# A recommendation network on one core: early stages in another order, and the dense part of the first layer made ahead for tiles 1 to 3

### Which function is being tuned?

```python
dense_out = mlp(dense, bW, bb)                    # 512 x 13 -> 512 -> 256 -> 128, relu after each layer
sparse_embeds = emb_tables[arange(26)[None, :], sparse]      # 512 x 26 rows of 128 floats
features = concatenate([dense_out[:, None, :], sparse_embeds], axis=1)      # 512 x 27 x 128
inter = einsum('bnd,bmd->bnm', features, features)
concat = concatenate([dense_out, inter[:, triu_i, triu_j]], axis=-1)        # 128 + 351 columns
out = mlp(concat, tW, tb)                         # -> 1024 -> 1024 -> 512 -> 256 -> 1, relu after each
```

### What does the change do?

The list of early stages is rearranged: the second layer of the bottom network is made in halves, as soon as the parts of the first are there, and the splits of the weights stand between its steps. The dense block of layer 0 is multiplied for tiles 1 to 3 ahead of tile 0's first product with X (stage ZD), and its result is kept in SBUF (zD) and added where Z was a plain copy. FT has one buffer in place of two, and the ring of gathered rows 19 slots in place of 20. The biases of the top layers (`wide`, 1 MB) are loaded after the moves of sets 0 and 1. From set 3 on, for the second set of a tile, two of the five small moves into X are issued by ScalarE (LM). Only set 1 has its gram in two parts. In the last tile the last bias comes in by a matmul with a row of ones and the last product is made in three parts.

```diff
-SPLIT = (1, 3)
-RING = 20
-FTBUFS = 2
+SPLIT = (1,)
+RING = 19
...
-    order = [("BT",), ("B0", 0), ("B0", 1), ("B0", 2), ("B0", 3), *cast(0, 1), ("B1", 0), *w(0), *cast(2, 3),
-             ("B1", 1), *w(1), *cast(4), ("F", 0, 0), ("B2",), *w(2), ("D0", 0), ("D0", 1), ("F", 0, 1), *cast(5), *w(3),
-             ("DS",), *w(4), ("F", 0, 2), *cast(6), ("F", 0, 3), *w(5), *gram("G", 0), *cast(7), ("EL", 0), ("EX", 0, 0),
-             ("EX", 0, 1), ("F", 1, 0), *cast(8), *w(6), ("F", 1, 1), ("X", 0), *w(7), *cast(9), *gram("GL", 1), ("EL", 1),
-             *cast(10), *w(8), ("M", 0, 0, 0, 0, 1), ("F", 1, 2), *w(9), ("F", 1, 3), ("M", 0, 0, 1, 0, 1),
-             *gram("GH", 1), ("EX", 1, 0), ("EX", 1, 1), ("X", 1), *cast(11), *w(10),
-             *cast(12, 13)]
+    order = [("BT",), ("B0", 0), ("B0", 1), ("B0", 2), ("B0", 3), ("B1", 0, 0, 2), *cast(0), *w(0), ("B1", 0, 2, 4),
+             *cast(1, 2), *w(1), ("G2", 0), ("B1", 1, 0, 2), *w(2), *cast(3), ("B1", 1, 2, 4), *w(3),
+             *cast(4), ("G2", 1), ("F", 0, 0), *w(4), ("B2", 0, 1), *cast(5), ("F", 0, 1), *w(5), ("B2", 1, 2), *cast(6), ("BD",),
+             ("D0", 0), *w(6), ("F", 0, 2), ("DS",), *cast(7), *w(7), ("F", 0, 3), *cast(8), *w(8), *gram("G", 0),
+             *cast(9, 10), ("EL", 0), ("F", 1, 0), ("EX", 0, 0), ("EX", 0, 1), *w(9), ("D0", 1), ("F", 1, 1),
+             *w(10), *cast(11), *gram("GL", 1), ("EL", 1), *w(11), *zd(1, 0), ("F", 1, 2), *zd(2, 0), ("F", 1, 3),
+             ("X", 0), *zd(1, 1), *gram("GH", 1), *cast(12), ("EX", 1, 0), ("EX", 1, 1), *zd(3, 0),
+             ("M", 0, 0, 0, 0, 1), ("M", 0, 0, 1, 0, 1), ("X", 1), *zd(2, 1), *zd(3, 1), *cast(13)]
...
-            order += m(1, 0, 4, 8) + z(1, 0) + f(1, 2) + f(1, 3) + m(1, 1, 4, 5) + turn(1, 0) + lo(1, 0) + e("X", 0)
-            order += m(1, 1, 5, 6) + grams("G", 1) + m(1, 1, 6, 8) + e("EL", 1) + z(1, 1) + m(2, 0, 0, 1) + e("EX", 1, 0)
-            order += turn(1, 1) + m(2, 0, 1, 4) + lo(1, 1) + e("EX", 1, 1)
...
-            order += m(2, 0, 4, 8) + e("X", 1) + z(2, 0) + [("M", k + 1, 0, 0, 0, 1)]
+            order += m(1, 0, 4, 8) + z(1, 0) + m(1, 1, 4, 6) + turn(1, 0) + e("X", 0) + lo(1, 0) + f(1, 2)
+            order += m(1, 1, 6, 7) + f(1, 3) + m(1, 1, 7, 8) + z(1, 1) + g("G", 1) + m(2, 0, 0, 1) + e("EL", 1) + turn(1, 1)
+            order += lo(1, 1) + e("LM", 1) + m(2, 0, 1, 4) + e("EX", 1, 0) + e("EX", 1, 1) + m(2, 0, 4, 8)
+            order += ([("F", 2 * k + 4, 0), ("F", 2 * k + 4, 1)] if k + 2 < TILES else []) + e("X", 1) + z(2, 0)
...
+def first_kt(k, layer):
+    return 1 if layer == 0 and k > 0 else 0
...
-        FT = sb("FT", [P, FTBUFS, SUB, FEATURES], F32)
+        FT = sb("FT", [P, SUB, FEATURES], F32)
+        zD = sb("zD", [P, TILES - 1, 2, BANK], F32)
...
+                for q in range(SP_MOVES if s in SHARED else 4):
+                    move_rows(sp, s, q)
...
-            sp.dma_start(wide[:, :], wide_row.partition_broadcast(P)).then_inc(wide_loaded, 16)
...
             for s in range(SUBS):
                 move_low(s)
+                if s == 1:
+                    sp.dma_start(wide[:, :], wide_row.partition_broadcast(P)).then_inc(wide_loaded, 16)
...
+                elif s[0] == "ZD":
+                    _, k, n = s
+                    pe.wait_ge(d_split, 1)
+                    pe.wait_ge(w_lo_made, 2)
+                    ps, full = t_bank(s)
+                    at = slice(BANK * n, BANK * n + BANK)
+                    hi, lo = Dhi[:, P * k:P * k + P], Dlo[:, P * k:P * k + P]
+                    for i, (a, b) in enumerate(((hi, whi[0]), (hi, wlo[0]), (lo, whi[0]))):
+                        last = nc.tensor.matmul(ps[:, :], a, b[:, 0, at], start=(i == 0), stop=(i == 2))
+                    last.then_inc(full, 1)
...
+        def put_dense(copy, eng, s):
+            _, k, n = s
+            t_wait_full(eng, s)
+            copy(zD[:, k - 1, n, :], psT[T_JOB[s] % TBUFS][:, :]).then_inc(zd_put(s)[0], 1)
+
         def put_features(copy, eng, s):
             n = T_JOB[s]
-            if s[1] >= FTBUFS:
-                eng.wait_ge(g_full, high_gram(s[1] - FTBUFS)[1])
+            if s[1] >= 1:
+                eng.wait_ge(g_full, high_gram(s[1] - 1)[1])
...
-                    if layer == 0:
+                    if layer == 0 and k == 0:
                         nc.vector.tensor_copy(z_of(k, layer, n), src).then_inc(z_put, 1)
+                    elif layer == 0:
+                        dve.wait_ge(*zd_put(("ZD", k, n)))
+                        nc.vector.tensor_tensor(z_of(k, layer, n), src, zD[:, k - 1, n, :], ALU.add).then_inc(z_put, 1)
...
+                    if layer == 2 and t >= 2:
+                        act.wait_ge(t_full[T_JOB["ZD", 3, 1] % TBUFS], T_JOB["ZD", 3, 1] // TBUFS + 1)
                     nc.scalar.copy(whi[layer][:, t, :], raw[layer][:, t, :]).then_inc(w_hi_made, 1)
...
+                elif s[0] == "LM":
+                    act.wait_ge(low_taken_dve, s[1] + 1)
+                    act.wait_ge(low_taken_act, s[1] + 1)
+                    for q in range(SP_MOVES, 4):
+                        move_rows(act, s[1], q)
+                    move_last(act, s[1])
```

More of the change, by code:

```diff
@@ L40 @@
 LOW_MOVES = 5
+SP_MOVES = 3
 GROUPS = SUB // 4
@@ L71 @@
 EARLY_PIECES = 12
+VIA_PSUM = 17
 def stages():
@@ L109, in d, with g @@
             return [("D0", 2 * k + 2 + s)] if more else []
-        def g(kind, s, c):
-            return [(kind, 2 * k + 2 + s, c)] if more else []
+        def g(kind, s):
+            return gram(kind, 2 * k + 2 + s) if more else []
         def e(kind, s, *part):
             return [(kind, 2 * k + 2 + s, *part)] if more else []
-        def first(stages):
-            return stages if k == 0 else []
         def before(*stages):
             return list(stages) if k > 0 else []
-        def grams(kind, s):
-            return g(kind, s, 0) + g(kind, s, 1)
@@ L126, in stages @@
         more = k + 1 < TILES
-        order += m(0, 0, 1, 4) + z(0, 0) + before(("A", k - 1, 2, 0), ("L", k - 1, 2, 0)) + m(0, 1, 0 if k else 1, 3)
+        order += m(0, 0, 1, 4) + (f(0, 1) if k == 1 else []) + z(0, 0) + before(("A", k - 1, 2, 0), ("L", k - 1, 2, 0)) + m(0, 1, 1, 3)
         order += turn(0, 0) + m(0, 1, 3, 4) + lo(0, 0) + z(0, 1) + before(("M3", k - 1))
         if k == 0:
[L130 to L136, removed]
@@ new lines, in stages @@
+            order += f(0, 0) + f(0, 1) + w(12) + m(1, 0, 0, 2) + turn(0, 1) + cast(14) + lo(0, 1) + f(0, 2) + d(0) + w(13)
+            order += m(1, 0, 2, 4) + cast(15) + f(0, 3) + w(14) + m(1, 1, 0, 1) + cast(16) + g("G", 0) + e("EL", 0)
+            order += m(1, 1, 1, 4) + e("EX", 0, 0) + e("EX", 0, 1) + d(1) + w(15) + f(1, 0) + m(1, 0, 4, 7) + w(16)
+            order += m(1, 0, 7, 8) + f(1, 1) + z(1, 0) + m(1, 1, 4, 6) + turn(1, 0) + lo(1, 0) + m(1, 1, 6, 8) + z(1, 1)
+            order += f(1, 2) + m(2, 0, 0, 1) + turn(1, 1) + f(1, 3) + m(2, 0, 1, 2) + lo(1, 1) + g("G", 1) + e("X", 0)
@@ L137, in stages @@
+            order += m(2, 0, 2, 8) + e("EL", 1) + e("LM", 1) + e("EX", 1, 0) + e("EX", 1, 1) + z(2, 0) + [("F", 4, 0)]
+            order += e("X", 1)
         elif more:
             order += f(0, 2) + f(0, 3) + m(1, 0, 0, 2) + turn(0, 1) + lo(0, 1) + [("Y", k - 1)] + m(1, 0, 2, 4)
-            order += grams("G", 0) + e("EL", 0) + m(1, 1, 0, 4) + e("EX", 0, 0) + e("EX", 0, 1) + d(1) + f(1, 0) + f(1, 1)
-            order += m(1, 0, 4, 8) + z(1, 0) + f(1, 2) + f(1, 3) + m(1, 1, 4, 5) + turn(1, 0) + lo(1, 0) + e("X", 0)
@@ L141, in stages @@
-            order += m(1, 1, 5, 6) + grams("G", 1) + m(1, 1, 6, 8) + e("EL", 1) + z(1, 1) + m(2, 0, 0, 1) + e("EX", 1, 0)
-            order += turn(1, 1) + m(2, 0, 1, 4) + lo(1, 1) + e("EX", 1, 1)
-            if k + 2 < TILES:
-                order += [("F", 2 * k + 4, 0), ("F", 2 * k + 4, 1)]
-            order += m(2, 0, 4, 8) + e("X", 1) + z(2, 0) + [("M", k + 1, 0, 0, 0, 1)]
-        else:
[L147 to L151, removed]
+            order += g("G", 0) + e("EL", 0) + m(1, 1, 0, 4) + e("EX", 0, 0) + e("EX", 0, 1) + d(1) + f(1, 0) + f(1, 1)
@@ L157 @@
 ORDER = stages()
-T_JOB = {s: n for n, s in enumerate(s for s in ORDER if s[0] in ("F", "A", "M3", "W"))}
+SHARED = [s[1] for s in ORDER if s[0] == "LM"]
+T_JOB = {s: n for n, s in enumerate(s for s in ORDER if s[0] in ("F", "A", "M3", "W", "ZD"))}
 T_STAGE = {n: s for s, n in T_JOB.items()}
-O_JOB = {s[:4]: n for n, s in enumerate(s for s in ORDER if s[0] == "M" and s[4] == 0)}
-W_JOB = {s: n for n, s in enumerate(s for s in ORDER if s[0] == "W")}
+O_JOB = {s: n for n, s in enumerate(dict.fromkeys(s[:4] for s in ORDER if s[0] == "M"))}
+W_JOB = {s: n for n, s in enumerate(s for s in ORDER if s[0] in ("W", "R"))}
 Z_JOB = {s: n for n, s in enumerate(s for s in ORDER if s[0] == "Z")}
+ZD_JOB = {s: n for n, s in enumerate(s for s in ORDER if s[0] == "ZD")}
 A_JOB = {s: n for n, s in enumerate(s for s in ORDER if s[0] == "A")}
@@ L169 @@
```

(114 more changed lines are left out.)

33 lines of the change are left out of this document (20 added, 13 removed).

### What does the profiler show before the change?

One profiled execution on the slowest core, in us unless ns is written; L12 is line 12 of the kernel. 1 busy time (PEld: TensorE's weight loads), 2 busy tenths in 40 slices (PEclk: granted clock), 3 DMA queues, 4 the chain that ended last, 5 costly groups with the idle time before them and its releaser, 6 DMA issues.

```text
span 189.9 us, 4880 instructions
## 1 busy us (share of the span) xinstructions
PE 166.5 (88%) x1982; PEld 127.9 (67%) x1982; DVE 89.4 (47%) x230; ACT 73.4 (39%) x167; POOL 100.1 (53%) x112
## 2 busy tenths in 40 slices
PE   1899964687389999996999999999999999999982
PEld 1445542354268878874888787788888788888881
DVE  4203788056435534972723735733382663331423
ACT  2647758450452612940622444612263531110210
POOL 4777777777777777777777777777100000000000
PEclk9999988576859999999999999999999999999999
DMA  4999999933222222332222232222100000000000
GB/s 95 320 368 393 387 386 363 311 76 62 49 59 55 54 55 47 60 64 63 49 50 58 59 59 54 57 55 57 29 6 4 5 10 0 0 0 0 3 0 0
DMA packets 9556, 18.15 MB, mean 96 GB/s; under 512 B 3864, under 2 KB 5144, under 8 KB 9407
## 3 DMA queue, kind: packets, MB, share of 16 engines
q1 hardware_dynamic: 5918, 11.00, 16.5%
q0 software_dynamic: 3328, 6.82, 16.3%
q10 hardware_dynamic: 288, 0.03, 0.1%
HBM read 17.60 MB, written 0.00 MB: 93 GB/s over the span
## 4 chain that ended last, share of the span: by engine, by line
PE 80%; DVE 8%; DMA 4%; issue 4%; SPq 2%; ACT 1%; DVEq 0%
PE psO L471 48%; PE psG L442 9%; PE psG L501 5%; PE psT L481 5%; PE psT L419 5%; DMA X<-low 3%; PE psT L517 3%; PE psT L534 3%; DVE wlo L617 3%; SPq L351 2%; DMA sp_idx<-in_sparse 1%; DVE X L575 1%; DVE z L665 1%; PE psO L508 1%; PE psG L495 1%
## 5 line engine op out<-in xcount | busy, mean ns | idle before, releaser
L392 POOL DMA_INDIRECT emb<-in_tables,rows x104 | 98.9, 951 | 33.1 <-issue 30.5
L471 PE MATMUL psO<-whi,hhi 128*128 128x512 f32 (+1 forms) x104 | 41.8, 402 | 0.1
L471 PE MATMUL psO<-whi,hlo 128*128 128x512 f32 (+1 forms) x104 | 39.0, 375 | 0.0
L471 PE MATMUL psO<-wlo,hhi 128*128 128x512 f32 (+1 forms) x104 | 39.0, 375 | 0.0
L725 ACT ACTIVATE hhi<-psT 128x512 fp32r<-128x512 f32 (+1 forms) x21 | 12.1, 578 | 49.2 <-PE psT L481 49.2
L617 DVE TENSOR_TENSOR wlo<-raw,psT 128x512 fp32r<-128x512 f32 x34 | 21.7, 681 | 15.3 <-PE psT L517 15.1
L671 DVE SCALAR_TENSOR_TENSOR hlo<-psT,hhi 128x512 fp32r<-128x512 f32 (+1 forms) x21 | 14.0, 666 | 24.8 <-ACT hhi L725 24.8
L546 ACT COPY FT<-psT 128x512 f32<-128x512 f32 x24 | 14.6, 626 | 24.2 <-PE psT L419 24.1
L442 PEld LDWEIGHTS psG<-FT 128*26 128x26 f32 (+1 forms) x1280 | 15.4, 108 | 10.4 <-issue 8.2
L442 PE MATMUL psG<-FT 128*26 128x26 f32 (+2 forms) x1280 | 18.7, 193 | 4.0 <-issue 1.7
L419 PE MATMUL psT<-ident,emb 128*128 128x128 f32 x104 | 17.2, 287 | 5.6 <-DMA emb<-in_tables,rows 5.3
(11 more groups left out here) (65 smaller groups left out, 163.5 us busy)
## 6 DMA issues: line engine op xcount, KB each, us to landing
raw<-in_tw SPq DMA_DIRECT2D x17, 512.0 KB, 12.7
emb<-in_tables,rows POOLq DMA_INDIRECT x104, 2.8
wide<-in_wide_row SPq DMA_DIRECT2D x1, 1024.0 KB
b<-in_bw SPq DMA_DIRECT2D x1, 512.0 KB, 3.7
b<-in_bw SPq DMA_DIRECT2D x1, 128.0 KB, 3.6
X<-low SPq DMA_DIRECT2D x8, 10.5 KB
X<-low SPq DMA_DIRECT2D x8, 8.2 KB
X<-low SPq DMA_DIRECT2D x8, 6.0 KB
```

The costliest lines, as they stand in the source:

```text
L392: nc.gpsimd.indirect_dma_start(out=emb[:, n % RING, :], out_offset=None, in_=tables, in_offset=bass.IndirectOffsetOnAxis(ap=rows[:, n:n + ...
L471: last = nc.tensor.matmul(ps, a, b, start=(t == 0 and i == 0), stop=(last_t and i == 2))
```

### What were the times without the change?

| what | before |
|---|---|
| times of three runs | 190.31, 191.72, 194.16 us (median 191.72) |
| the profiled execution | 191.79 us, its span 189.9 us |
| busy share of TensorE, VectorE, ScalarE, GpSimd | 88%, 47%, 39%, 53% |
| mean granted TensorE clock | 0.946 |
| bytes moved by DMA | 18.15 MB |

### Faster or slower?

Run time went down by 5.2%.

| | before | after |
|---|---|---|
| median | 192.94 us (190.31 to 195.31, 4 runs) | 181.75 us (179.90 to 183.21, 4 runs) |
| span of the profiled execution | 189.9 us | 181.1 us |
| mean granted TensorE clock in it | 0.946 | 0.962 |
| TensorE instructions | 1982 | 1856 |

The ratio of after to before is 0.948, with a 95% interval of 0.932 to 0.964: faster by 5.2%. Ratios leave disturbed runs out; medians are over all runs.

What follows compares the result with a forecast made beforehand. TensorE was taken as the bound from 80 to 185 us, but not from 20 to 60 us. Terms 4.2 + 0.9 + 0.8 + 1.0 - 0.7 = 6.2 us took 191.7 to 185.5 us, range 181.5 to 190.

Steps and rivals of the forecast that it cites:

- Dense part out of the full stage: Tiles 1 to 3: their dense block moves from the stage where TensorE is busy (80 to 185 us) into early idle time, gaining 4.2 us.
- work taken out of that stage comes off the end one for one: From 80 to 185 us, TensorE busy 101.60 of 105 us: any work removed there shortens the kernel by its full length.
- Early order: Before the first X-fed product: biases no longer ahead of the small moves, so it starts about 1 us sooner; 1.0 us gained.
- The split of the last piece of layer 1: This weight split moves ahead, out of the busy TensorE stage: two matmuls, 0.9 us gained.
- The end: Last tile: last bias add leaves the chain (0.44 us), later low part hides behind products (about 0.4 us); 0.8 us gained.
- The interaction of the next tile starts later: Gram to Xlo takes about 7.8 us, less some 1.4 by split issues, against 7.1 us of products; 0.7 us lost.
- The rival to the forecast: Single FT buffer and half-clock early matmuls start the first product 4 us later: about 191 us; within 2% given 0.24.

### Why the prediction came out as it did

The main cause of the gain is the new order of the early stages. With the dense part of tiles 1 to 3 put back into its own tile, and everything else of the change kept, the kernel took 183.29 us; that is 9.5 of the 11.0 us between the medians (192.76 and 181.75). In its trace the first product with X starts at 48.69 us and not at 52.92, and the copy of tile 0's second half of layer 0 comes at 55.33 and not at 60.48 us: 5.15 of the 9.2 us between the two spans are gained there, ahead of everything that the change does to later tiles. Another 3.1 us are gained from there to the first such copy of tile 1, where the gram of set 3 is made in one part and not in two, and 1.3 us behind the first one of tile 3, where the new end stands.

What the order does is seen on VectorE. Before, it stood for 6.6 us (33.5 to 40.1 us) in front of set 0's moves into X while weight splits and set 1's copies were due. In the changed kernel those stand ahead of the split of X, its waits in the same stretch (30 to 42 us) are 3.4 us in all, none of them for these moves, and set 1's gram, its X and the first product with X come earlier. That this wait holds the first product back is shown in the kernel before: loading the 1 MB of biases later shortens it from 6.6 to 4.0 us and starts the first product 2.85 us earlier (190.57 us against 193.35, ratio 0.988, 0.976 to 0.9997; in the trace of its longest run, though, the lead is gone at the first change of tile, behind twelve matmuls at half clock). That it is the whole of what the order brings is not shown: TensorE's waits for gathered rows fell too, from 5.3 to 3.2 us, and what each of the many moved stages does was not taken apart.

The prediction gave 185.5 us in a range of 181.5 to 190, and the kernel took 181.75 us. The direction was right; the sum of 6.2 us was short, and its terms were sized wrong in both directions.

- **Dense part out of the full stage, 4.2 us.** This was the largest term, and the step that failed: "work taken out of that stage comes off the end one for one". It is worth 1.5 us in the medians (183.29 with it in place, 181.75 with it ahead, ranges overlapping), and 0.4 us without the longest runs, so that it gains anything is not clear of the noise. In the traces the full stage does give back some 2.4 us: 0.5 to 0.67 us by each second half and 0.5 us by the first half of tile 2. The first halves of tiles 1 and 3 save nothing; that of tile 1 had been running in TensorE's wait for Xlo, and without it that wait was 2.60 us in place of 1.58. And the early stage was not hollow enough: with the 18 matmuls ahead the first product with X starts at 51.90 us and not at 48.69, and 1.9 us of that are left at tile 0's second half. Doing them ahead and once more in place took 186.94 us, 3.7 us over doing them in place only.
- **Early order, 1.0 us.** The start moved from 52.92 to 51.90 us, the 1.0 us forecast. But that is the net of 4.2 us of earlier start and 3.2 us of work put ahead of it, so the term was far too small for what the order does. Its reason, the biases out of the way of the moves, is right for the kernel before and makes no difference in the changed list: with the biases put back to their early place the changed kernel took 181.60 us.
- **The clock.** The sum had no term for it. The first nine matmuls with X took 4.01 us before and 2.07 us after, since TensorE has work in its wait for Xlo and comes to them at full clock. Part of the half clock is only moved: the six dense matmuls from 46.95 to 49.67 us, which stand ahead of them, are at half clock now. Six fillers in that wait gave 2.58 us in the kernel before. So at most 1.4 to 1.9 us in this place; whether they reach the end is not shown, as the filled kernel's time was 0.997 of before (0.992 to 1.003).
- **The gram of set 3.** The change makes it in one part, which takes 128 small matmuls out of the full stage, and the sum left it out. With the two parts put back alone the kernel took 183.85 us, 2.1 us more. In the traces this gram took 5.0 us in two parts and 1.75 us in one, and some of the difference went into the wait for Xlo. Of the parts of the change that were put back by themselves it cost the most.
- **The split of the last piece of layer 1, 0.9 us.** Not measured by itself; in the trace of before its two matmuls hold TensorE for 0.47 us (59.74 to 60.21), half of the term.
- **The end, 0.8 us.** 0.80 us in the traces, from the second-last copy of a product to the last accumulation.
- **The interaction of the next tile starts later, a loss of 0.7 us.** The mechanism was right at the first change of tile and the size was not: TensorE waits 2.60 us there for Xlo (2.07 us with the biases loaded early), and not at all at the next one. The estimate took the rate from a later tile, where 7.1 us of work stand behind the gram; here they are 79.57 to 84.40, 4.8 us. ScalarE's issue of two moves was counted as a saving of 1.4 us, and it also holds ScalarE's copies into X for 2.65 us, so that they end at 85.84 us; what the sharing brings in all was not measured.
- **The rival to the forecast** had the extra matmuls delay the first product by 4 us. They do delay it, by 3.2 us, but against a start that had become 4.2 us earlier.

That the time fell at the low edge of the range is thus no credit to the sum: its largest term nearly fell away, and two that it had too small or not at all, the order and the gram, brought more.

### What carries over to other kernels?

Ask of work that is to be moved out of a full stage what it stood beside: if it filled a wait that the next step has anyway, taking it out lays the wait bare. And look in the stage that feeds the full one for an in-order engine that stands in front of a transfer while it has other work due; here 6.6 us of that on VectorE went with a first product 4.2 us earlier. Reordering the engine's list took the wait away, moving 1 MB out of the transfer's way took 2.6 us of it, and the kernel with both (181.75 us) was no faster than that with the reordering alone (181.60 us). Count the instructions of a diff per stage before adding up its terms: one set taken out of a tuple, so that its gram is made in one part, was worth 2.1 us, and the headline of the change 1.5 us at most.

### What did the runs show of the hardware?

A filler at half clock can pay at the engine's next work: six matmuls of 0.43 us in a wait of some 2 us let the next nine run in 2.58 us and not 4.01, though the kernel's time did not move clear of the noise (ratio 0.997, 0.992 to 1.003).

The length of a wait alone does not decide the clock behind it. At the same place, the first change of tile, TensorE stood for 1.58 us with the dense part in place and for 2.07 us in the changed kernel with the biases loaded early and kept the full clock; it stood for 1.83 us with the dense part made twice and for 2.60 us in the changed kernel, and fell to half clock within the next four matmuls.

Inside the streams of small gram matmuls there are gaps of 0.3 to 2.0 us that the profile puts down to "issue" (1.3 us in the changed kernel at 45 us, 1.1 us up to 82 us with the gram of set 3 in two parts, 2.0 us up to 147 us with the dense part made twice). Behind each of these three the clock was at half for a while. They differ from kernel to kernel, and what they are was not tested.
